# Moving the routing, its scatters and the first expert weights inside a one-core attention and expert block on Trainium2

## The diff under test

- DVE keeps both choices in one tile. `route_positions` reads the sums straight from PSUM: one copy and one scan (`tensor_tensor_scan` with `keep` as a reset) replace eight additions and the copy to `cums`. `route_records` handles both choices in one pass, and the slot's expert term comes from the choice's index (`I1`, `I2`).
- New steps. Batches 0 and 1: logits +0, softmax and choices +1, counts, positions and records +2. Batch 2: +0, +1, +2, counts +3, positions +4, records +5. `counts` stands behind the keys product of its step on PE instead of between the halves of the values product.
- `state` runs ahead of the normalisation, statistics and routing in DVE's step.
- POOL scatters batches 0 and 1 in steps +3 (eight), +4 and +5 (four each) and waits at +6; batches 2 and 3 are scattered after the loop, 32 indirect DMAs in a row. `EARLY_TABLE` becomes 37: the table is read at step 37, the rows are gathered at 38, the transposes come at the ends of steps 40 and 42. The records are double-buffered, and DVE waits for a free buffer only from b = 2 on.
- The first weights: w1's parts 0 to 3 are loaded at steps 35, 38, 41 and 44, w2's part 0 at 42; before, w1's 0 to 2 at 36, 39, 42 and part 3 behind the loop, w2's part 0 at 43. After the loop ACT does the first relu ahead of the last `normalize_x1`, and SP stores that tile behind a load.
- PE's warm-up products read `ones`; 34 products of one column are added, 22 of them ahead of the wait for the constants and 12 at the loop's first steps.

```diff
-        base = sa("base", [P, NT + 1, E])
-        m = sa("m", [P, 8, NT])
-        slot_i = sa("slot_i", [P, 2, NT], I32)
-        rec = sa("rec", [P, 2, NT, 2])
-        RM, RS, G1, G2, I1, WS, VA, SL = range(8)
+        totals = sa("totals", [P, E, NT + 1])
+        keep = sa("keep", [P, E, NT + 1])
+        base = sa("base", [P, E, NT + 1])
+        m = sa("m", [P, 11, NT])
+        slot_i = sa("slot_i", [P, 2, 2, NT], I32)
+        rec = sa("rec", [P, 2, 2, NT, 2])
+        RM, RS, G1, G2, I1, I2, VA, VB, SA, SB, WS = range(11)
 
...
         GATES = 9
-        COUNTS, SCATTER = 3, 5
+        LOGITS, GATE_VALUES, CHOICES, COUNTS, POSITIONS, RECORDS = ((0, 0, 0), (1, 1, 1), (1, 1, 2), (2, 2, 3), (2, 2, 4),
+                                                                     (2, 2, 5))
+        SCATTERS = (3, 3, 4, 5)
+        LANDED = 6
         EARLY_BATCHES = 2
-        EARLY_TABLE = (EARLY_BATCHES - 1) * NT + ROUTE + SCATTER + 4
-        EARLY_TURN = {EARLY_TABLE + 3: (0, 1), EARLY_TABLE + 4: (2, 3)}
-        EARLY_LOADS = {NTILES + KV: 0, NTILES + KV + 3: 1, NTILES + KV + 6: 2}
-        EARLY_W1 = {EARLY_TABLE + 3: 0, EARLY_TABLE + 6: 1}
+        EARLY_TABLE = (EARLY_BATCHES - 1) * NT + ROUTE + LANDED
+        EARLY_TURN = {EARLY_TABLE + 3: (0, 1), EARLY_TABLE + 5: (2, 3)}
+        EARLY_LOADS = {NTILES + VK: 0, NTILES + VK + 3: 1, NTILES + VK + 6: 2, NTILES + VK + 9: 3}
+        EARLY_W1 = {EARLY_TABLE + 2: 0, EARLY_TABLE + 6: 1}
+        EARLY_W2 = NTILES + VK + 7
         EARLY_W1_AT = {2 * j - 4: j for j in range(2, PAIRS)}
         EARLY_W2_AT = {2 * j - 1: j for j in range(1, PAIRS)}
...
                     sp.wait_ge(k_full, NTILES)
                 if t in EARLY_LOADS:
                     load_w1(0, EARLY_LOADS[t])
-                if t == STEPS - 4:
+                if t == EARLY_W2:
                     sp.wait_ge(num_full, NTILES - NT)
                     load_w2(0, 0)
                     load_b2(0)
-            store_normed(NTILES - 1)
-            load_w1(0, 3)
             sp.wait_ge(num_full, NTILES)
             load_w2(0, 1)
+            store_normed(NTILES - 1)
             load_w1(0, 4)
             load_w2(0, 2)
             load_w1(0, 5)
...
-
-                pool.wait_ge(rec_done, TOP_K * b + c + 1)
+            def scatter(b, part):
+
+                pool.wait_ge(rec_done, b + 1)
...
-                    b = batch_at(t, ROUTE + SCATTER + part)
-                    if b is not None:
+                    b = batch_at(t, ROUTE + SCATTERS[part])
+                    if b is not None and b < EARLY_BATCHES:
                         if b == 0 and part == 0:
                             pool.wait_ge(tab_stored, 32)
-                        scatter(b, part // 2, NT // 2 * (part % 2))
+                        scatter(b, part)
...
-                b = batch_at(t, ROUTE + SCATTER + 4)
-                if b is not None:
+                b = batch_at(t, ROUTE + LANDED)
+                if b is not None and b < EARLY_BATCHES:
                     scatter_landed(b)
...
-            scatter(B - 2, 1, NT // 2)
-            scatter_landed(B - 2)
-            for c in range(TOP_K):
-                for first in (0, NT // 2):
-                    scatter(B - 1, c, first)
-            scatter_landed(B - 1)
+            for b in range(EARLY_BATCHES, B):
+                for part in range(4):
+                    scatter(b, part)
+                scatter_landed(b)
             for i in range(2):
...
 
-            normalize_x1(NTILES - 1)
             act.wait_ge(b1_landed, 16)
             b1_load(0, 0)
             relu(0, 0)
+            normalize_x1(NTILES - 1)
...
-                step(ve_.tensor_copy(base[:, 0, :], base[:, NT, :]))
-                for t in range(NT):
-                    step(ve_.tensor_tensor(base[:, t + 1, :], base[:, t, :], cums[:, 1, E * t:E * (t + 1)], ALU.add))
-                step(ve_.tensor_tensor(pos[:], cums[:, 0, :].rearrange("p (t e) -> p t e", e=E), base[:, 0:NT, :],
-                                       ALU.add))
+                step(ve_.tensor_copy(totals[:, :, 0], base[:, :, NT]))
+                dve.wait_ge(cum_full, b + 1)
+                step(ve_.tensor_copy(totals[:, :, 1:NT + 1],
+                                     cum_bank(b)[:, R:2 * R].rearrange("p (t e) -> p e t", e=E)))
+                step(ve_.tensor_tensor_scan(base[:].rearrange("p e t -> p (e t)"), keep[:].rearrange("p e t -> p (e t)"),
+                                            totals[:].rearrange("p e t -> p (e t)"), 0.0, ALU.mult, ALU.add))
+                ve_.tensor_tensor(pos[:].rearrange("p t e -> p e t"),
+                                  cum_bank(b)[:, 0:R].rearrange("p (t e) -> p e t", e=E), base[:, :, 0:NT],
+                                  ALU.add).then_inc(cum_read, 1)
+                dve.wait_ge(cum_read, b + 1)
 
                 step(ve_.tensor_tensor(col(WS), col(G1), col(G2), ALU.add))
                 step(ve_.tensor_scalar(col(WS), col(WS), W_EPS, None, ALU.add))
+                step(ve_.reciprocal(col(WS), col(WS)))
                 assert k[1] == PARTS[3], k[1]
...
                 if b == EARLY_BATCHES - 1:
-                    ve_.tensor_scalar(early[:], base[:, NT, 0:1], float(TT), None, ALU.min).then_inc(early_done, 1)
+                    ve_.tensor_scalar(early[:], base[:, 0, NT:NT + 1], float(TT), None, ALU.min).then_inc(early_done, 1)
...
-            def route_records(b, c):
-
-                step, k = stepper(b, 4 + c)
-                if c == 0:
-                    if b >= 1:
-                        dve.wait_ge(recs_free, b)
-                    step(ve_.reciprocal(col(WS), col(WS)))
-                step(ve_.tensor_tensor(tmp[:], pos[:], oh[:, c], ALU.mult))
-                step(ve_.tensor_reduce(col(SL), tmp[:], AX.X, ALU.add))
-                step(ve_.tensor_scalar(col(VA), col(SL), float(CAP), float(SLOTS), ALU.is_ge, ALU.mult))
-                step(ve_.tensor_tensor(col(SL), col(SL), col(VA), ALU.add))
-                step(ve_.tensor_tensor(tmp[:], oh[:, c], ecap[:].unsqueeze(1).to_broadcast([P, NT, E]), ALU.mult))
-                step(ve_.tensor_reduce(col(VA), tmp[:], AX.X, ALU.add))
-                step(ve_.tensor_tensor(slot_i[:, c, :], col(SL), col(VA), ALU.add))
-                step(ve_.tensor_tensor(rec[:, c, :, 1], col(G1 + c), col(WS), ALU.mult))
-                ids = tok_id[:, b * NT:(b + 1) * NT]
-                ve_.tensor_copy(rec[:, c, :, 0].bitcast(I32), ids).then_inc(rec_done, 1)
-                assert k[1] == PARTS[4 + c], k[1]
-
-            def first_records(b):
-
-                route_records(b, 0)
-
-            def second_records(b):
-
-                route_records(b, 1)
+            def route_records(b):
+
+                step, k = stepper(b, 4)
+                if b >= 2:
+                    dve.wait_ge(recs_free, b - 1)
+                both = lambda c: m[:, c:c + 2, :]
+                step(ve_.tensor_tensor(tmp[:], pos[:].unsqueeze(1).to_broadcast([P, 2, NT, E]), oh[:], ALU.mult))
+                step(ve_.tensor_reduce(both(SA), tmp[:], AX.X, ALU.add))
+                step(ve_.tensor_scalar(both(VA), both(SA), float(CAP), float(SLOTS), ALU.is_ge, ALU.mult))
+                step(ve_.tensor_tensor(both(SA), both(SA), both(VA), ALU.add))
+                step(ve_.scalar_tensor_tensor(out=slot_i[:, b % 2], in0=both(I1), scalar=float(STRIDE), in1=both(SA),
+                                              op0=ALU.mult, op1=ALU.add))
+                step(ve_.tensor_tensor(rec[:, b % 2, :, :, 1], both(G1),
...
+                b = batch_at(t, KVD - 1)
+                if b is not None:
+                    state(b)
                 v = tile_at(t, NORM)
                 if v is not None:
                     normalize_x(v)
                 v = tile_at(t, STATS)
                 if v is not None:
                     statistics(v)
-                for piece, at_step in ((route_logits, ROUTE), (route_gates, ROUTE + 1), (route_choices, ROUTE + 2),
-                                       (route_positions, ROUTE + COUNTS), (first_records, ROUTE + COUNTS + 1),
-                                       (second_records, ROUTE + COUNTS + 2)):
-                    b = batch_at(t, at_step)
+                for piece, steps in ((route_logits, LOGITS), (route_gates, GATE_VALUES), (route_choices, CHOICES),
+                                     (route_positions, POSITIONS), (route_records, RECORDS)):
+                    b = routed_at(t, steps)
                     if b is not None:
                         piece(b)
                 for k in EARLY_TURN.get(t, ()):
                     rows_lo(0, k)
                 if t in EARLY_W1:
                     w1_lo_part(0, EARLY_W1[t])
-                b = batch_at(t, KVD - 1)
-                if b is not None:
-                    state(b)
                 r = tile_at(t, QUERY)
                 if r is not None:
                     queries_mapped(r)
...
-            read_counts(B - 1)
```

(57 more changed lines are left out.)

37 lines of the change are left out of this document (18 added, 19 removed).

## The program it belongs to

```python
x = x + attention(layernorm(x))          # phi(q) (phi(k)^T v) / (phi(q) . sum phi(k)), 16 heads of 32, phi = elu + 1
xf = layernorm(x).reshape(4096, 512)
gates = softmax(xf @ gating_w)                        # 8 experts
topk_w, topk_idx = top_k(gates, 2)
norm_w = topk_w / (sum(topk_w) + 1e-8)
onehot = (flat_e[:, None] == arange(8))               # (token, choice) items in order
position = (cumsum(onehot, axis=0) - 1)[item, flat_e] # place of an item in its expert's queue
valid = position < 1280
h = relu(buf[e] @ w1[e] + b1[e]); out_e = h @ w2[e] + b2[e]    # 512 -> 2048 -> 512 for the rows in buf[e]
x = x + sum over the two choices of out_e * norm_w where valid
```

## Baseline

| | us |
|---|---|
| median of 3 runs | 2086.13 |
| lowest and highest | 2081.88 to 2088.33 |
| the profiled execution's own time | 2083.56 |
| its span in the profile | 2081.9 |
| PE busy | 1997.2 (96%) |
| DVE, ACT, POOL busy | 925.4, 622.1, 438.3 |

### Its profile

The page is one execution under the profiler, slowest core; times in us unless marked ns, Lnnn a source line. Parts: engine busy times, 40 slices in busy tenths (PEclk is TensorE's granted clock), DMA queues, the critical chain, the costliest instruction groups (busy, mean ns, idle before and its releaser), DMA issues.

```text
span 2081.9 us, 29847 instructions
## 1 busy us (share of the span) xinstructions
PE 1997.2 (96%) x10552; PEld 1765.5 (85%) x10553; DVE 925.4 (44%) x1811; ACT 622.1 (30%) x961; POOL 438.3 (21%) x535
## 2 busy tenths in 40 slices
PE   8999999996999979999999999999999999999996
PEld 7899988986889969998998878889988988888895
DVE  5355566676732443346333432353244334334332
ACT  4433333332321331234122322232124123223221
POOL 1022224446521220221122021121120120220221
PEclk9999999998999989999999999999999999999998
DMA  7111222134420540244023321431143242232221
GB/s 188 65 51 62 81 78 67 56 104 145 127 41 21 152 97 0 40 111 116 20 40 91 101 55 26 126 84 23 30 111 98 38 111 91 45 101 92 55 41 20
DMA packets 115409, 156.15 MB, mean 75 GB/s; under 512 B 28560, under 2 KB 61456, under 8 KB 115344
## 3 DMA queue, kind: packets, MB, share of 16 engines
q1 hardware_dynamic: 93744, 112.13, 17.1%
q0 software_dynamic: 21600, 43.16, 11.3%
HBM read 113.16 MB, written 42.10 MB: 75 GB/s over the span
## 4 chain that ended last, share of the span: by engine, by line
PE 89%; issue 3%; DVE 3%; ACT 2%; POOL 2%; DMA 1%; SPq 0%; ACTq 0%; POOLq 0%; DVEq 0%
PE bank L1388 16%; PE bank L1389 16%; PE bank L1390 16%; PE pair_v L1388 7%; PE pair_v L1390 7%; PE pair_v L1389 7%; PE pair_o L1390 5%; PE pair_o L1389 4%; PE pair_o L1388 4%; PE bank L1396 1%; PE pair_v L1407 1%; PE bank L1512 1%; PE pair_o L1407 1%; POOL slot_table L569 1%; PE pair_o L1606 1%
## 5 line engine op out<-in xcount | busy, mean ns | idle before, releaser
L939 DVE CAST h_hi<-h 128x512 fp32r<-128x512 f32 x320 | 138.9, 434 | 859.7 <-ACT h L702 859.6
L555 POOL DMA_INDIRECT out_dram<-ys,tab_s x80 | 129.1, 1614 | 1035.7 <-ACT ys L689 1017.4
L1388 PE MATMUL bank<-w_hi,h_hi 128*128 128x512 f32 x752 | 296.3, 394 | 0.0
L1389 PE MATMUL bank<-w_lo,h_hi 128*128 128x512 f32 x752 | 295.0, 392 | 0.0
L1390 PE MATMUL bank<-w_hi,h_lo 128*128 128x512 f32 x752 | 294.9, 392 | 0.0
L702 ACT ACTIVATE h<-pair_v,b_cur 128x512 f32<-128x512 f32 x160 | 110.2, 689 | 510.1 <-PE pair_v L1390 510.1
L1388 PE MATMUL bank<-et_hi,w_hi 128*128 128x384 f32 (+1 forms) x640 | 230.5, 360 | 29.6 <-issue 17.8
L702 ACT ACTIVATE h<-bank,b_cur 128x512 f32<-128x512 f32 x160 | 109.9, 687 | 494.0 <-PE bank L1390 483.6
L1390 PE MATMUL bank<-et_hi,w_lo 128*128 128x384 f32 (+1 forms) x640 | 229.0, 358 | 0.0
L1389 PE MATMUL bank<-et_lo,w_hi 128*128 128x384 f32 (+1 forms) x640 | 228.6, 357 | 0.0
L1390 PE MATMUL pair_v<-et_hi,w_lo 128*128 128x384 f32 (+1 forms) x640 | 227.6, 356 | 0.0
(11 more groups left out here) (252 smaller groups left out, 3561.6 us busy)
## 6 DMA issues: line engine op xcount, KB each, us to landing
w_raw<-L_ffn_w_dram SPq DMA_DIRECT2D x128, 512.0 KB, 3.6
xb<-_attn_hidden_states_dram SPq DMA_DIRECT2D x32, 256.0 KB, 2.7
xr<-_attn_hidden_states_dram SPq DMA_DIRECT2D x32, 256.0 KB, 3.2
out_dram<-x SPq DMA_DIRECT2D x32, 256.0 KB, 3.5
normed<-x1n SPq DMA_DIRECT2D x32, 256.0 KB, 3.5
normed<-zrow SPq DMA_DIRECT2D x1, 2048.0 KB, 8.4
out_dram<-zrow SPq DMA_DIRECT2D x1, 2048.0 KB, 13.2
b_cur<-L_ffn_b_dram SPq DMA_DIRECT2D x8, 256.0 KB, 4.1
```

The source lines that it names most:

```text
L555: nc.gpsimd.indirect_dma_start(out=out, out_offset=bass.IndirectOffsetOnAxis(ap=tab_s[:, h, 0:1].bitcast(I32), axis=0), in_=ys[:, h, :], i ...
L939: ve_.tensor_copy(h_hi[:, mm % 4, :], h32[:, mm % 2, :]).then_inc(h_split_hi, 1)
L1388: mm_(out_, lh, rh, start=(first and c == 0), stop=False, skip_group_check=shared)
L1389: mm_(out_, lh, rl, start=False, stop=False, skip_group_check=shared)
```

## Measured

The edit saved 1.1% of the run time.

The changed kernel takes 2063.4 us (median; 2059.3 to 2064.8), the kernel before 2087.2 beside it: a ratio of 0.989, with a 95% interval of 0.986 to 0.991. The forecast was 2059. The profiled execution has a span of 2063.2 us, 18.7 less than before.

What follows compares the result with a forecast made beforehand. PE's work plus its gaps was taken to set the end. Loop and its end 20 - 0.7 - 1 = 18, code 9: 2086.1 - 27 = 2059 us; range 2052 to 2066, with rivals (a) and (b) 2050 to 2077.

Steps and rivals of the forecast that it cites:

- The loop and its end: Attention loop to PE's first product behind it: that product at 504 instead of 524.0 at full clock, 20 us gained.
- DVE would be late: Late loop steps: DVE's early-tile work falls behind in the short steps, 0 to 7 us, taken as 4.5.
- State and counts: Loop up to step 33: PE's `kvb` waits, their half clock and a counts wait go, 4.4 + 1.5 + 2.0 = 7.9 us.
- Fewer operations: DVE's positions and records: 14 operations for 32, 3.3 us a batch against 7, paying through `lgs` waits and late steps.
- w2's half: Behind the loop: w2's first half, finished by DVE behind the last tile's logits, costs 0.7 us.
- The second tile: Behind the loop: POOL's 32 scatters in a row make PE wait 0 to 10 us for this tile's rows, taken as 1.
- (b): Rival, chance 0.12: POOL's 32 scatters bind, second tile's rows 8 us late; 2069 with the code's gain, 2077 without.
- (c): Rival, chance 0.05: shifted code makes each of seven expert turns miss a block, 25 us at 3.6 each; 2094.
- The code: Turn from expert 0 to 1: the loop's code on seven blocks, not eight, avoids the slow second branch, 8.9 us.
- (a): Rival, chance 0.30: the loop's code behaves as before, the second branch at the experts' turn misses as well; 2068.
- The small products: PE's start: 34 added products last under 9 us beside existing waits; between 3 lost and 2 us gained, taken as 0.

Runs made afterwards that it cites:

- e8: The changed kernel with only `state` moved back to the end of DVE's step; 2064.9 us, 0.991 of the kernel before.
- e5: The changed kernel without its 34 small products, PE's code shifted by 72 instructions of waits ahead of the early gather's wait; 2055.7 us, 0.987 of before.
- e12: The kernel before with PE's code shifted by 72 instructions and `state` ahead of the normalisation; 2070.4 us, 0.993 of before.
- e9: The changed kernel without small products, code shifted by 72, three quarters of batch 2's scatters in steps 44 and 46; 2051.1 us, 0.984 of before.
- e7: The kernel before with nothing but PE's code shifted by 72 instructions of waits; 2074.8 us, 0.996 of before.
- e2: The changed kernel without its small products and with no shift of code in their place; 2058.2 us, 0.989 of before.
- e4: The changed kernel without its small products, PE's code shifted by 256 instructions of waits; 2081.5 us, 1.001 of before.
- e3: The changed kernel without its small products, PE's code shifted by 32 instructions of waits; 2082.0 us, 1.000 of before.
- e1: The changed kernel without its small products, PE's code shifted by 136 instructions of waits instead; 2060.1 us, 0.991 of before.

## Review

### Why the prediction was right, and the step that failed

The time is 4 us above the forecast and well inside its range. That it is so near is partly luck. The forecast was summed against the profiled execution, and from trace to trace the change took 18.7 us off and not 27; e8, whose end is that of after, is also 18.5 us below the kernel before beside it. The medians of the first comparison are 23.8 apart because the profiled execution before was 3.7 us below its median and the one after 1.4 above. One step was 9 us off, and the others together gave about what was forecast: e5, which has every part but the small products, took 2055.7 beside 2083.4, 27.7 us less (26.2 by the spans), where 27 were forecast.

The code's place, the small products, the state's place and batch 2's scatters were each tested by a run. No run undid the early table and gather, the relu's order, the counts' place, the shorter routing or the weights by itself; their shares are read from the traces.

- *The loop and its end (20 us).* In e5 the early rows are there at 464.1 (forecast 465.6), and the first product behind the loop starts at 502.7 (forecast 504). In after they come 7.2 and 7.1 us later, at 471.2 and 509.8, with the start's loss in them. The relu's wait is gone. That DVE would be late by 4.5 us was right as a sum: from the landing to that product are 38.6 us, and 38.4 had been counted. What went otherwise: the arrival is at 456.6 in e5 (454.1 had been counted), so the wait for the gather is 7.5 and not 12.
- *State and counts (7.9).* Waits right: `kvb` 0.6, `cnt` none. The attribution was too simple: with the routing shorter the state's move is worth 1.9 us at the arrival (e8), and alone it is worth 8.0 there (e12).
- *Fewer operations.* The scan took 308 ns; 300 had been taken. The two 64-column forms of 467 ns became one of 128 columns and 284 ns.
- *w2's half.* 1.2 us of wait where 0.7 had been taken.
- *The second tile (1, bounds 0 to 10).* 3.1 us. The 32 scatters took 511.2 to 562.3 with the landing between; five of them took 1.9 to 2.0 us:

```profile
511.24 1.11 POOL L581 DMA_INDIRECT slot_table<-rec,slot_i  x1 [0.52 <-issue]
512.66 1.97 POOL L581 DMA_INDIRECT slot_table<-rec,slot_i  x1 [0.31 <-issue]
...
538.60 0.97 POOL L581 DMA_INDIRECT slot_table<-rec,slot_i  x1 [2.44 <-DMA slot_table<-rec,slot_i]
```

  That is the mechanism of rival (b), at 3 us and not 8, though its condition came true: from the first scatter to the last one's end are 51.1 us, less 2.4 for the landing, so 1.52 us a scatter where it named 1.5. From the last one's end to PE's first transpose (577.6) are 15.3 us, and from the first product behind the loop to there 67.8, where 63 to 67 were forecast. e9 shows that the wait was to be had back. By its own terms (b) comes to 2068 and not 2069, since 1 us of the wait was in the forecast already, and (c) to 2093 and not 2094.
- *The code (8.9).* The turn's gap fell by 9.2, the first branch stayed slow (3.5 us) and no later turn was. e7 gives 8.6 for it alone. The working had a flaw that by luck did no harm: it counted a shift of 69 instructions, and it was 137, since each product is four instructions. Both lie in the good stretch; e5 has the place that was reasoned about. For rival (a): the Trainium skill (Runtime: NRT & Kernel Launch, Instruction fetch mechanics) says that only two lines are kept; the trace disagrees, with 1600 instructions of loop and three packets of code in all of 740 to 2000 us. The same section gives TensorE 128 KiB, or 2048 instructions, which are eight blocks of 256. The trace agrees as far as a loop on seven blocks goes, whose later branches take 0.22 us at most. By that size a loop on eight would fit too, and it had a slow second branch (e2, e4) and in e3 slow later turns; no run shows why.
- *The small products (0, bounds -3 to +2).* This is the step that failed: 9.0 us at the start, 7.1 of them still there at the first product behind the loop. Two errors. A float32 product is two matmuls with two weight loads, so 34 are 68 at 0.216 us, 14.6 us and not under 9 (even 34 times the 0.27 us taken is 9.3). The trace of before showed it: its eight warm-up products stand there as 16 matmuls. And the cover was named but not added up. PE's three gaps at the start of before are 1.5 (when `ones` is set in after) to 3.7, then 1.6 and 0.9 us, under 5 together: even 9 us of products would have stuck out by more than 4. The lower bound should have been -10. The rows of before, PE's timeline (start, us, instruction, [idle before <- releaser]):

```profile
3.70 1.22 PE L1379 MATMUL bank<-ident 128*128 128x128 f32 x4 [3.70 <-POOL headmask L508]
6.52 1.12 PE L1396 MATMUL bank<-ident,xn 128*128 128x128 f32 x4 [1.60 <-DVE xn L982]
7.43 2.77 PE L1379 MATMUL bank<-ident 128*128 128x128 f32 x12
11.06 0.56 PE L1388 MATMUL pair_v<-wv_hi,xt_hi 128*128 128x268 f32 x1 [0.86 <-DVE wv_lo L903]
```

### What to carry to other kernels

When work is placed "in a wait", add up both sides: the waits' microseconds from the timeline and the work's, counted in the instructions the profile shows and not in calls of the source. Where a branch of a long loop is slow, look at which blocks of 256 instructions the loop covers: a shift of a few dozen instructions in a place where the engine waits anyway moves it, but measure it, since the wrong few dozen cost 20 us here. And an engine's queue that is unloaded behind a loop (GpSimd's scatters here) is best refilled in those steps where nobody waits for that engine's next result.

### What the runs showed of the hardware

- Satisfied waits as instructions of their own on TensorE start 107 ns apart (136 in 14.4 us in e1, 256 in 27.4 in e4).
- A float32 product of one column costs TensorE as much as one of 128 (two times 0.21 to 0.22 us); the trace of after has as many weight loads beside its matmuls, 60 in 12.9 us.
- One loop of about 1600 instructions (counted from the code), behind a first branch of 3.3 to 3.9 us, had branches of 0.2 us with its code shifted by 72 and 136, one of 8.9 to 9.1 us with 0 and 256, and one of 8.7 and four more of 3.6 to 4.8 us with 32, in one trace of each.
